# Attention scores as per-head fp32 matmuls on 32-row strips in a transformer block

**Profiler page.** The page is one execution under the profiler, slowest core; times in us unless marked ns, Lnnn a source line. Parts: engine busy times, 40 slices in busy tenths (PEclk is TensorE's granted clock), DMA queues, the critical chain, the costliest instruction groups (busy, mean ns, idle before and its releaser), DMA issues.

```text
span 2449.9 us, 37017 instructions
## 1 busy us (share of the span) xinstructions
PE 2413.3 (99%) x14078; PEld 2125.0 (87%) x14078; DVE 1404.8 (57%) x2728; ACT 896.7 (37%) x1698; POOL 159.0 (6%) x181
## 2 busy tenths in 40 slices
PE   6999999999999999999999999999999999999998
PEld 5899999999999999999999788888888888888887
DVE  7766666666676766667677344444444444444443
ACT  4645454545454544444443122222222222222221
POOL 3100000000000000000001000000000000000000
PEclk9999999999999999999999899999999999999999
DMA  5211101111111111111112311001111111111000
GB/s 211 99 55 35 57 32 54 36 50 42 43 48 39 52 39 52 39 52 39 52 40 91 104 35 35 18 17 34 34 34 34 34 34 34 34 34 34 6 28 35
DMA packets 56485, 115.09 MB, mean 47 GB/s; under 512 B 4352, under 2 KB 4352, under 8 KB 56192
## 3 DMA queue, kind: packets, MB, share of 16 engines
q1 hardware_dynamic: 53840, 105.14, 12.7%
q0 software_dynamic: 2608, 9.44, 1.1%
HBM read 81.01 MB, written 33.56 MB: 47 GB/s over the span
## 4 chain that ended last, share of the span: by engine, by line
PE 96%; DVE 2%; ACT 1%; DMA 1%; issue 0%; POOL 0%; SPq 0%; DVEq 0%; ACTq 0%
PE bank L1298 29%; PE bank L1057 16%; PE bank L1307 14%; PE bank L1126 8%; PE bank L1088 7%; PE bank L1065 7%; PE bank L1106 6%; PE bank L1113 2%; PE bank L1098 2%; PE bank L1121 1%; PE bank L1074 1%; PE bank L1286 1%; PE bank L1046 1%; DMA stage_m<-in_wmod_t 1%; ACT qpad_h L537 0%; DVE qpad_l L715 0%
## 5 line engine op out<-in xcount | busy, mean ns | idle before, releaser
L980 DVE TENSOR_TENSOR hid<-bank,sil 128x512 f32<-128x512 f32 x192 | 132.9, 692 | 586.0 <-ACT sil L637 586.0
L637 ACT ACTIVATE sil<-bank 128x512 f32<-128x512 f32 x192 | 114.9, 598 | 776.7 <-PE bank L1298 776.7
L1106 PEld LDWEIGHTS bank<-v_rows,masked 128*128 128x128 f32 x2048 | 335.7, 191 | 16.3
L1057 PE MATMUL bank<-hh,wqkv_h 128*128 128x256 f32 x1024 | 311.6, 304 | 5.8 <-DVE hl L689 4.3
L1057 PE MATMUL bank<-hl,wqkv_h 128*128 128x256 f32 x1024 | 310.5, 303 | 0.0
L1106 PE MATMUL bank<-v_rows,masked 128*128 128x33 f32 x2048 | 303.5, 239 | 0.0
L1298 PE MATMUL bank<-g_h,wg 128*128 128x512 f32 x768 | 301.3, 392 | 0.0
L1307 PE MATMUL bank<-wd,hid_h 128*128 128x512 f32 x768 | 300.3, 391 | 0.2 <-DVE hid_l L985 0.2
L1298 PE MATMUL bank<-g_l,wg 128*128 128x512 f32 x768 | 299.8, 390 | 0.0
L1298 PE MATMUL bank<-g_h,wu 128*128 128x512 f32 x768 | 299.2, 390 | 0.0
L1298 PE MATMUL bank<-g_l,wu 128*128 128x512 f32 x768 | 299.1, 389 | 0.0
(11 more groups left out here) (136 smaller groups left out, 4211.1 us busy)
## 6 DMA issues: line engine op xcount, KB each, us to landing
xb<-in_x SPq DMA_DIRECT2D x32, 512.0 KB, 4.0
xres<-in_x SPq DMA_DIRECT2D x64, 256.0 KB, 3.4
x_dram<-xres SPq DMA_DIRECT2D x64, 256.0 KB, 2.0
x1b<-x_dram SPq DMA_DIRECT2D x16, 1024.0 KB, 7.7
out_x<-y SPq DMA_DIRECT2D x15, 1024.0 KB, 5.2
piece<-in_w_ffn SPq DMA_DIRECT2D x32, 288.0 KB, 2.9
stage_m<-in_wmod_t SPq DMA_DIRECT2D x6, 1024.0 KB, 8.3
wg<-in_w_ffn POOLq DMA_DIRECT2D x1, 3072.0 KB, 12.1
```

The source lines that it names most:

```text
L637: act.activation(sil[:, k % 2], bank[4 + 2 * (k % 2)][:], ACT.Silu, scale=W_SCALE)\
L980: dve.tensor_tensor(hid[:, k % 2], bank[5 + 2 * (k % 2)][:], sil[:, k % 2], ALU.mult)\
L1057: last = pe.matmul(ring[b][:, s * TB:(s + 1) * TB], ws[q][:, k, s * C + g * P:s * C + (g + 1) * P], hs[q][:, k], start=(r == 0), stop=(r = ...
L1106: last = pe.matmul(bank[u][:, at_col:at_col + HV], masked[:, g, j], v_rows[:, parity, c, n * HV:(n + 1) * HV], start=False, stop=(n % (H / ...
```

**Starting point.**

| | before |
|---|---|
| median of 3 runs | 2451.12 us (2450.63 to 2451.78) |
| span of the profiled execution | 2449.9 us |
| TensorE matmul, weight load, busy | 2413.3 us (99%), 2125.0 us (87%) |
| VectorE, ScalarE, GpSimd busy | 1404.8 us (57%), 896.7 us (37%), 159.0 us (6%) |
| mean granted TensorE clock | 0.995 |
| TensorE's share of the chain that ended last | 96% |

**Reference program.**

```python
q_prime = jax.nn.elu(q) + 1.0
k_prime = jax.nn.elu(k) + 1.0
kv_cumsum = jnp.cumsum(jnp.einsum('bhtd,bhte->bhtde', k_prime, v), axis=2)
context = jnp.einsum('bhtd,bhtde->bhte', q_prime, kv_cumsum)
norm = jnp.einsum('bhtd,bhtd->bht', q_prime, jnp.cumsum(k_prime, axis=2))
out = context / (norm[..., None] + EPS)
```

**Change tried.** The score matmuls are no longer run over 128 rows with a padded q. For each group g of four heads and each head j in it, one fp32 matmul reads the 32 rows of that head from q and k as they lie in `qk`, and writes 128 columns of bank j. A chunk now has 16 such matmuls instead of 12 with 512 columns. `qpad`, `k_h`, `k_l`, the ScalarE and VectorE instructions that fill them, and their semaphores go. A bank now holds one head of each group, so the mask instruction of bank j writes head j of all four groups, and a bank's scores are complete with the last group. All scores of a block's first chunk stand behind `turn_ctx`.

```diff
-            def spread_high(chunk, parity, c):
-                for j in range(HG):
-                    rows = slice(HD * j, HD * (j + 1))
-                    act.activation(qpad_h[rows, :, j], qk[rows, parity, :, 0, c * CH:(c + 1) * CH], ACT.Copy)
-                act.activation(k_h[:], qk[:, parity, :, 1, c * CH:(c + 1) * CH], ACT.Copy).then_inc(pad_h_ready, 1)
...
             def mask_scores(chunk):
-                for n, g in enumerate(SCORE_ORDER):
-                    dve.wait_ge(scores_done, 4 * chunk + n + 1)
-                    dve.tensor_tensor(masked[:, g], bank[g][:, :].rearrange("p (j t) -> p j t", j=HG),
-                                      causal[:].unsqueeze(1).broadcast_to((P, HG, CH)), ALU.mult)\
+                for j in range(HG):
+                    dve.wait_ge(scores_done, 4 * chunk + j + 1)
+                    dve.tensor_tensor(masked[:, :, j], bank[j][:, :].rearrange("p (g t) -> p g t", g=KC),
+                                      causal[:].unsqueeze(1).broadcast_to((P, KC, CH)), ALU.mult)\
                        .then_inc(masked_ready, 1)
-
-            def spread_low(chunk, parity, c):
-                dve.wait_ge(pad_h_ready, chunk + 1)
-                for j in range(HG):
-                    rows = slice(HD * j, HD * (j + 1))
-                    dve.tensor_tensor(qpad_l[rows, :, j], qk[rows, parity, :, 0, c * CH:(c + 1) * CH],
-                                      qpad_h[rows, :, j].bitcast(F32), ALU.subtract)
-                dve.tensor_tensor(k_l[:], qk[:, parity, :, 1, c * CH:(c + 1) * CH], k_h[:].bitcast(F32),
-                                  ALU.subtract).then_inc(pad_l_ready, 1)
...
-            def scores(chunk, places):
-                for n in places:
-                    g = SCORE_ORDER[n]
-                    if n == 0:
-                        pe.wait_ge(pad_l_ready, chunk + 1)
-                    if n == 2 and not (isinstance(chunk, int) and chunk == 0):
-                        pe.wait_ge(ctx_ready, chunk)
-                    for q in range(3):
-                        last = pe.matmul(bank[g][:], (k_h, k_h, k_l)[q][:, g],
-                                         (qpad_h, qpad_l, qpad_h)[q][:, g].rearrange("p j t -> p (j t)"),
-                                         start=(q == 0), stop=(q == 2))
-                    last.then_inc(scores_done, 1)
+            def scores(n, parity, c):
+                chunk = 2 * n + c
+                pe.wait_ge(qk_ready, 4 * n + 4)
+                if not (isinstance(chunk, int) and chunk == 0):
+                    pe.wait_ge(ctx_ready, chunk)
+                here = slice(c * CH, (c + 1) * CH)
+                for g in range(KC):
+                    for j in range(HG):
+                        rows = slice(HD * j, HD * (j + 1))
+                        last = pe.matmul(bank[j][:, g * CH:(g + 1) * CH], qk[rows, parity, g, 1, here],
+                                         qk[rows, parity, g, 0, here], start=True, stop=True)
+                        if g == KC - 1:
+                            last.then_inc(scores_done, 1)
...
             def step(i, half, parity, first, has_x, has_proj):
                 n, other = i + 1, 1 - parity
-                scores(2 * i, (0, 1))
                 if not first:
...
                     turn_ctx(2 * i - 1, ring[0])
-                scores(2 * i, (2, 3))
+                scores(i, parity, 0)
...
-                scores(2 * i + 1, (0, 1, 2, 3))
+                scores(i, parity, 1)
```

More of the change, by code:

```diff
@@ L49, in adaln_block @@
     MID = 1
-    SCORE_ORDER = (2, 3, 0, 1)
     TURN_AT = KF - 4
@@ L111, in adaln_block @@
         wg_full = at("wg_full", (P, KC, F), F32, stage_at)
-        qpad_h = at("qpad_h", (P, KC, HG, CH), F32R, stage_at + KC * F * 4)
-        qpad_l = at("qpad_l", (P, KC, HG, CH), F32R, stage_at + (KC * F + KC * HG * CH) * 4)
-        assert KC * F == KC * 3 * C and HG * CH == C
+        assert HG * CH == C
         phase1_at = top[0]
@@ L128, in adaln_block @@
         v_rows = sb("v_rows", (P, 2, 2, H * HV), F32)
-        k_h = sb("k_h", (P, KC, CH), F32R)
-        k_l = sb("k_l", (P, KC, CH), F32R)
         masked = sb("masked", (P, KC, HG, CH), F32)
@@ L234, in adaln_block @@
         v_ready = sem("v_ready")
[L235 to L238, removed]
         scores_done = sem("scores_done")
@@ L450, in _ @@
                 .then_inc(wqkv_mid_ready, 1)
-            pool.wait_ge(cols_ready, 1)
-            pool.memset(qpad_l[:].bitcast(F32), 0.0).then_inc(pad_l_cleared, 1)
             rstd_of(1)
@@ L560, in _ @@
                 elu(0, g, g % 2)
-            act.wait_ge(pad_h_cleared, 1)
-            act.wait_ge(qk_ready, 4)
-            spread_high(0, 0, 0)
             turn_in(1, bank[2:4])
@@ L581, in step @@
                     elu(i + 1, 0, 1)
-                act.wait_ge(scores_done, 8 * i + 4)
-                spread_high(2 * i + 1, parity, 1)
                 if has_proj:
@@ L593, in step @@
                     k_in(i + 1, 0, ring[0], 1 - parity)
[L594 to L597, removed]
                 if not has_proj:
@@ L855, in _ @@
             elu_sum(0, 1, 0)
-            dve.memset(qpad_h[:].bitcast(F32), 0.0).then_inc(pad_h_cleared, 1)
             elu_sum(0, 2, 0)
@@ L860, in _ @@
             elu_sum(0, 3, 0)
-            dve.wait_ge(pad_l_cleared, 1)
-            spread_low(0, 0, 0)
             dve.wait_ge(bias_rows_loaded, 32)
@@ L894, in step @@
                     elu_sum(i + 1, 0, other)
-                spread_low(2 * i + 1, parity, 1)
                 if has_proj:
@@ L929, in step @@
                 ctx_low(2 * i, 0, ring[1])
-                if has_proj:
-                    spread_low(2 * i + 2, other, 0)
                 if not has_proj:
```

**Estimate beforehand.** TensorE was taken to bound the attention blocks. Savings of 1.0 us (odd chunk) and 0.3 us (boundary) times 32 blocks, 42 us, plus about 5 us at the start, less a few for drains, gave 2408 us, range 2365 to 2510.

**Outcome.** Faster: a run takes 2.9% less time than it did.

After the change the kernel takes 2381.97 us (median of 4 runs, 2377.57 to 2382.94) against 2451.33 us: a ratio of 0.9713, 95% interval 0.9699 to 0.9727. The profiled execution's span is 2381.2 us. It is 69 us faster, where 43 us were forecast (42 us from the blocks, about 5 us from the start, less a few); the time lies inside the range.

The account below looks back on a forecast made before the run.

Parts of the forecast that it names:

- 42 us from the blocks: Attention blocks: about 1.0 us saved at the odd chunk and 0.3 us at the boundary, times 32 blocks, 42 us.
- about 5 us from the start: Start of the kernel: first scores waited 4.46 us for the spreading of q and k; about 5 us more gain.
- That only TensorE's time counts: Attention blocks: TensorE hardly ever idles, so work leaving VectorE and ScalarE was off the path, except at the start.
- That the strips overlap only in pairs, 1.8 us a chunk: Chunk's 16 score matmuls: a second record runs beside the next strip's first, 16 x 0.11, about 1.8 us.
- Fourfold overlap: Score matmuls: full overlap of the four strips would give about 2370 us; no chance of its own given.
- The gain at a block's second chunk: Odd chunk of a block: with overlap, the scores save about 1.0 us.
- a few us against it: Changes of tiling mode drain the array; drains take back a few us of the whole gain.
- The wait at the block boundary: Boundary: the context's transposes must wait until about 797.9 for the second of four ScalarE moves; saving there only 0.3 us.
- That VectorE's last split caps the gain at the boundary at 0.3 us: Block boundary: VectorE's last split, 799.51 + 0.69, allows no more than the 0.3 us saving.
- The strongest other side, serial strips and a slower kernel: Strips' weight loads are serial: each chunk loses 0.7 us, the boundary another 0.7 us; 2513 us; slower had chance 0.29.

**Why the prediction was right in its direction and too small by more than a third.**

**The main cause.** The kernel became 69 us faster (2451.33 us to 2381.97 us) because the score matmuls of four heads run at the same time on four 32-row strips of TensorE. TensorE fills the span (98% busy after, 99% before), and the scores of a chunk (128 tokens) cost it 1.10 us instead of 2.85 us. With the same 16 matmuls in an order that keeps one strip busy for four matmuls in a row, a chunk's scores took 2.74 us and the kernel 2497.39 us; with two strips alternating, 1.65 us and 2416.45 us.

**That only TensorE's time counts: right as far as measured.** Leaving out the spreading of q and k (but for the first chunk) and keeping the padded matmuls gave 2449.91 us, a ratio of 0.9992 (0.9982 to 1.0001) to the kernel before, although VectorE and ScalarE did about 200 us less each. So the large drop of their busy time in the profile after is no part of the gain that these runs show, except at the start: the first scores, which had waited 4.46 us for the spreading, start 4.7 us earlier. The strip matmuls with the spreading kept were not run.

**That the strips overlap only in pairs, 1.8 us a chunk: wrong, too long.** The prediction reckoned, in effect, that matmuls start in program order, so that a matmul's second record could run beside the next strip's first one and no more: 16 times 0.11 us. The trace shows sets of four starts 7 ns apart and 0.11 us between the sets: eight sets, 0.90 us from the first start to the last, and 1.10 us to the next instruction. This term of the sum was sized at 1.8 us and measured 0.9 us. Fourfold overlap had been named as a lower case, with about 2370 us and no working; it is the case that came, at 2381.97 us. That the starts need not follow the order of the strips is also seen with one strip after the other: there the next strip begins about three records before the strip ahead of it is through.

**The gain at a block's second chunk: 1.0 us forecast, 1.6 us measured.** From the last transpose of k to the first matmul of v, it takes 2.88 us before and 1.31 us after. The difference between 1.31 us and the 0.90 us in which the scores start is what the steps to the strips and back take: 0.20 us from the last 128-row matmul to the first strip's and 0.20 us on the way out, where two 128-row fp32 records lie 0.11 us apart. The matmul that follows also has its successor about 0.1 us later (at the block boundary 0.22 us instead of 0.12 us). That is about 0.3 us a chunk, an estimate of some 19 us in all; the forecast had set a few us against it, which was too little. The Trainium skill (TensorEngine Tiling (Array Packing), Key Properties) says that a change of tiling mode drains the engine; the trace fits that with these numbers, though no record shows the drain itself.

**The wait at the block boundary: right.** The two score groups that stood ahead of the context's transposes used to hide ScalarE's first moves of `hf` (the modulated input of the next block, moved in four pieces) out of the bank that these transposes write. After the change TensorE waits there at 30 boundaries, 21.4 us in total. Moving the old padded scores behind the transposes, with nothing else changed, costs the same 21.4 us of waits and makes the kernel 29.5 us slower (2480.99 us, ratio 1.0118, 1.0102 to 1.0135). If it costs as much in the kernel after, the strips by themselves gain 69 and 29.5 us, some 99 us, and the order gives nearly a third of that back.

**That VectorE's last split caps the gain at the boundary at 0.3 us: wrong.** VectorE splits `hf` in two halves into high and low parts for the projections, and the prediction let the projections wait for the second. The boundary, from the first transpose of the next block's normed input to the first projection matmul, became 0.7 us shorter (4.10 us to 3.44 us). In the code the first six projection matmuls need only the first split; the second holds back the seventh. In the trace after, the projections begin at 757.90 while that split runs from 757.71 to 758.40, and the seventh starts at about 758.7, so it did not wait for it.

**The sum.** Per block: the strips take out 1.57 us at the second chunk and 1.56 us at the boundary (5.00 us with the old scores in the new order, 3.44 us after), the order gives back 0.90 us, and the slower first matmuls behind the scores 0.2 us: 2.03 us, against 1.95 us measured. The forecast had 1.3 us. In the two traces the steps from the first block to the last take 59.5 us less, the time up to the first chunk's state matmuls 7.1 us less, the end of phase 1 0.7 us and phase 2 1.4 us less: 68.7 us, the whole difference of the spans. The 1.4 us are no effect of the change's own instructions: the granted clock rose 5.0 us into phase 2 before and 1.8 us into it after. Part of the errors cancelled: the overlap and the gain at the boundary were put too low, the way into the strips and back too cheap.

**The strongest other side, serial strips and a slower kernel: ruled out for this order, and true for another.** The price of serial strips was put at 3.5 us a chunk. With one strip after the other the scores took 2.74 us, little less than the padded ones, and the kernel was 1.7% slower than before the change, since the boundary's wait and the way into the strips and back remain. Some 16 us of its time are stretches at a lower granted clock.

**What to carry to other kernels.**

When heads have 32 channels, run their matmuls on the four 32-row strips as they lie, with one bank for each strip as here (a shared bank was not tried), and let neighbours in program order be on different strips: the loop over strips inside made 1.10 us of what the same matmuls with that loop outside took 2.74 us for. When matmuls on the critical engine get shorter or move, look for what they used to hide: here 0.7 us of ScalarE's time at each boundary came out as a wait. Busy time taken off engines that do not set the pace is no gain; about 200 us each off VectorE and ScalarE moved nothing here.

**What the runs showed of the hardware that was not expected.**

Plain fp32 matmuls, two records each, overlap fourfold on four strips although they are only 128 columns long and each needs its own weights: four matmuls with their weight loads in 0.22 us, the pace at which one 128-row fp32 matmul with 132 columns goes.

A strip's matmuls may start before those that stand ahead of them in program order on another strip. With one strip after the other, the last matmul of each strip raises a semaphore, and its second record would be the 8th, 16th and 24th of the chunk in program order for the first three strips; in all 64 chunks of the trace it is the 11th, 19th and 27th to start.

With one strip after the other the granted clock fell six times between 200 us and 1250 us, a part of phase 1 in which it was 1.00 in the five other kernels. Two stretches of that kernel (columns: stretch, length, then busy time and instructions of PE, PEld, DVE, ACT and POOL, the granted clock, DMA share and GB/s):

```profile
352.00:358.00 6.00, 6.00 (x35) 6.00 (x35) 0.72 (x2) 1.68 (x5) 1.08 (x1) 0.63 0.00 0
500.00:900.00 400.00, 393.52 (x3064) 365.70 (x3063) 200.60 (x437) 120.12 (x258) 32.71 (x37) 1.00 0.13 43
```

The clock was at its lower level, 1.2 GHz, for most of the first stretch, with TensorE busy throughout, and at 2.4 GHz in the second; each of the six lasts 3 to 7 us. All six begin at a block boundary, 2.2 to 3.2 us after TensorE's wait for `hf` there has ended, while the scores run one strip at a time. The kernel before with the order alone has the same wait and no such fall. They lengthen the mean block to 43.1 us where the median is 42.6 us, about 16 us over the profiled execution; the kernel's times spread more widely than the others' (2486.94 to 2502.87 us), and its slowest execution has the lowest mean clock (0.987 against 0.993 in its fastest). Why the clock falls at six boundaries and not at the others was not tried.
